# The clip of 21 rounded weight matrices, run on GpSimd in two halves instead of on VectorE

**Profile.** How to read it: one execution, slowest core, us unless ns; L and a number is a source line. 1 busy time by engine, 2 the same in 40 slices (tenths; PEclk the granted TensorE clock), 3 DMA queues, 4 the chain that set the end, 5 groups by cost and what they waited for, 6 DMA issues and landing times. The chain is left out here.

```text
span 571.7 us, 8342 instructions
## 1 busy us (share of the span) xinstructions
PE 360.6 (63%) x1956; PEld 196.8 (34%) x1982; DVE 451.1 (79%) x1113; ACT 366.1 (64%) x441; POOL 137.9 (24%) x126
## 2 busy tenths in 40 slices
PE   5910000000368367388534899989989999999970
PEld 2300000000144244256333455545534455554530
DVE  3899999999779879756786788878868888888850
ACT  3666657754466956755793777767757777787840
POOL 3000110100011011000024234445434554535222
PEclk9975555555597687779855999999999999999987
DMA  6955999997468978995044995766766355443422
GB/s 191 413 242 211 393 425 432 427 425 329 146 213 331 381 289 339 380 396 245 1 150 143 395 368 133 201 156 175 182 186 149 60 84 84 61 81 58 55 38 37
DMA packets 25141, 128.70 MB, mean 225 GB/s; under 512 B 3152, under 2 KB 3408, under 8 KB 16912
## 3 DMA queue, kind: packets, MB, share of 16 engines
q1 hardware_dynamic: 11328, 80.89, 36.7%
q0 software_dynamic: 11664, 43.14, 28.3%
q10 hardware_dynamic: 2112, 4.19, 2.0%
HBM read 86.10 MB, written 42.12 MB: 224 GB/s over the span
## 5 line engine op out<-in xcount | busy, mean ns | idle before, releaser
L642 PE MATMUL bank<-arena_w,arena 128*128 x610 | 141.5, 382 | 5.5 <-DVE arena L1258 3.4
L706 ACT ACTIVATE w_junk<-arena_w 128x4096 int8<-128x4096 f32 x24 | 86.7, 3613 | 54.3 <-DMA arena_w<-downT_in 24.6
L478 POOL DMA_INDIRECT out<-arena,tile_tokens x39 | 68.6, 1760 | 127.1 <-DMA out<-arena,tile_tokens 91.5
L642 PEld LDWEIGHTS bank<-arena_w,arena 128*128 128x128 bf16 x624 | 60.1, 98 | 71.0 <-issue 7.9
L1258 DVE TENSOR_TENSOR arena<-bank,arena 128x512 f32<-128x512 f32 x78 | 53.6, 687 | 28.5 <-ACT arena L820 28.5
L454 POOL DMA_DIRECT2D rounded_weights<-w_out x24 | 19.0, 796 | 231.0 <-DVE w_out L946 231.0
L662 PE MATMUL bank<-arena_w,arena 128*128 x300 | 72.7, 386 | 1.1 <-issue 0.4
L816 ACT ACTIVATE arena<-bank 128x512 f32<-128x512 f32 x78 | 46.6, 597 | 37.3 <-PE bank L642 37.3
L506 PE MATMUL bank<-abs_part,ones_f 128*128 (+1 forms) x48 | 11.6, 311 | 88.2 <-ACT w_junk L706 66.1
L997 DVE TENSOR_SCALAR_CACHE_REDUCE arena<-arena_w,now 128x512 f32<-128x512 f32 x80 | 54.6, 741 | 0.2
L470 POOL DMA_INDIRECT arena<-token_rows,tile_tokens x39 | 42.8, 1097 | 34.9 <-DVEq L1230 14.7
(11 more groups left out here) (208 smaller groups left out, 581.2 us busy)
## 6 DMA issues: line engine op xcount, KB each, us to landing
rounded_weights<-w_out POOLq DMA_DIRECT2D x24, 1024.0 KB, 11.3
arena_w<-gateT_in SPq DMA_DIRECT2D x8, 2048.0 KB, 9.1
arena_w<-upT_in SPq DMA_DIRECT2D x8, 2048.0 KB, 10.9
arena_w<-downT_in SPq DMA_DIRECT2D x8, 2048.0 KB, 11.6
arena_w<-rounded_weights SPq DMA_DIRECT2D x16, 1024.0 KB, 8.4
arena_w<-rounded_weights SPq DMA_DIRECT2D x16, 512.0 KB, 7.9
arena<-x_in SPq DMA_DIRECT2D x4, 1024.0 KB, 7.8
out<-arena ACTq DMA_DIRECT2D x4, 1024.0 KB, 8.7
```

The lines of the kernel that those rows point to most:

```text
L478: pool.indirect_dma_start(sums[:, :], bass.IndirectOffsetOnAxis(ap=tile_tokens[:, i:i + 1], axis=0), y_sb[i % 2], None, compute_op=ALU.add ...
L642: last = nc.tensor.matmul(bank[2 * hf + m][:, :], xT[par][:, k, :], slot_w[:, bass.ds(at + (m * WLEN + k * I + hf * 512), 512)], start=(k ...
L706: nc.scalar.activation(into, stage[s], ACT.Abs, accum_out=abs_part[:, bass.ds(k, 1)]).then_inc(s_abs, 1)
```

**Starting point.**

| what | value |
|---|---|
| time, median of 3 runs | 576.65 us (575.96 to 578.29) |
| the profiled execution's own time | 573.45 us |
| its span in the profile | 571.7 us |
| VectorE busy in the span | 451.1 us (79%) |
| ScalarE busy | 366.1 us (64%) |
| TensorE matmul busy | 360.6 us (63%) |
| GpSimd busy | 137.9 us (24%) |
| clip on VectorE, 128 x 4096 | 24 of them, 29.3 us, mean 1229 ns |

**Reference program.**

```python
def weight_quant(w):
    scale = 1.0 / jnp.maximum(jnp.mean(jnp.abs(w)), EPS)
    return jnp.clip(jnp.round(w * scale), -1.0, 1.0) / scale
...
sim = jnp.einsum('bhnd,bhmd->bnm', Q, K) / (jnp.sqrt(jnp.float32(d)) * H)
threshold = jax.lax.top_k(sim, k)[0][:, :, -1:]          # k = 153 of 512
A_learned = jax.nn.sigmoid(sim) * (sim >= threshold)
...
for e in range(E):
    y_e = expert_ffn(x, gate_w[e], up_w[e], down_w[e])   # bitlinear, relu squared, bitlinear
    out = out + combine[:, e:e + 1] * y_e
```

**Change tried.** GpSimd clips the first 21 matrices. For each it waits for the rounding, clips the int16 buffer in two halves of 2048 columns, waits for both, marks the matrix clipped, and then issues the store as before. VectorE's calls of `clip` for these 21 matrices are gone; the last three matrices are still clipped on VectorE.

```diff
+        s_halves = sem("clip_halves")
...
+            HALVES = 2
+            def clip(k):
+                s, turn = place_of(k)
+                pool.wait_ge(s_w8[s], turn + 1)
+                for half in range(HALVES):
+                    part = w_out[s][:, half * WLEN // HALVES:(half + 1) * WLEN // HALVES]
+                    pool.tensor_scalar(part.bitcast(BF16), part, 1.0, -1.0, ALU.min, ALU.max).then_inc(s_halves, 1)
+                pool.wait_ge(s_halves, HALVES * k + HALVES)
+                pool.engine_nop().then_inc(s_clipped[s], 1)
...
             for k in range(W_REST + 1):
+                clip(k)
                 keep(k)
...
                 count({0: lambda: weight_scale(k),
-                       TT // 2 + 1: lambda: (weight_scale(k + 1), rounded(k + 1, 1, j), clip(1, j)),
-                       TT - 3: lambda: clip(0, j),
-                       TT - 1: lambda: (weight_scale(k + 2), rounded(k + 2, 2, j), clip(2, j))})
+                       TT // 2 + 1: lambda: (weight_scale(k + 1), rounded(k + 1, 1, j)),
+                       TT - 1: lambda: (weight_scale(k + 2), rounded(k + 2, 2, j))})
...
                 weight_scale(k + 1, source=bank[6])
-                clip(0, ADJ_TURN + b)
                 rounded(k + 1, 1, ADJ_TURN + b)
-                clip(1, ADJ_TURN + b)
...
-                if b == 0:
-                    clip(2, LAST_TURN[2] - 2)
```

**After the run.** Change in run time: +1.6%.

| what | before | after |
|---|---|---|
| time, median of 4 runs each | 576.89 us | 585.22 us |
| ratio to before, 95% interval | 1 | 1.0159 (1.0095 to 1.0223) |
| the profiled execution's own time | 573.45 us | 584.7 us |
| its span in the profile | 571.7 us | 582.9 us |
| VectorE busy in the span | 451.1 us | 464.6 us |

The account below looks back on a forecast made before the run. The prediction took VectorE to bound the counting stage: of 14 us of clips taken off, 8 us come back, less 4 us of collisions, about 4 us gained, the adjacency stage giving nothing. It forecast 572.5 us, range 564 to 583 us.

Parts of the forecast that it names:

- VectorE bounds the counting stage and 14 us of clips leave its path: Counting stage: VectorE, busy 48.4 of 50 us, is the bound; 12 clips of about 1.15 us take 14 us off.
- The loads let VectorE get 8 us ahead: Counting stage: full DMA engines limit the gain; VectorE gets some 8 us ahead before it waits for data.
- The 3.8 us: Counting stage: the third matrix's scale is made 3.8 us after its sum was ready, which leaves VectorE room to get ahead.
- Collisions cost 1 us a round, 4 us in all: Counting stage: roundings or short threshold steps meeting a half clip wait up to 1.7 us; 1 us a round, 4 in all.
- The adjacency stage gives nothing, as VectorE waits there for TensorE anyway: Adjacency stage: VectorE waits 2.1 us for TensorE's sum in each batch, so its two clips come out of slack; no gain.
- The other side: GpSimd's clip far slower, or holds of 1.7 us or more at most of 42 halves; some 585 us, chance of slower 0.23.
- The earlier stores: Adjacency stage: stores issued earlier slow the loads on its path; named with the holds in the case of some 585 us.

**Why the prediction was wrong.**

The prediction was 572.5 us (564 to 583), 4 us faster; measured were 585.22 us, 8.3 us slower. The main cause of the measured outcome: while a half clip of GpSimd runs (1.89 us), VectorE's roundings, predicated copies, two-input operations and some small ones that meet it stand still until it ends, some of the roundings until the next half has ended too. And the time that VectorE saved was worth next to nothing. Three steps of the prediction failed: the 8 us gained in the counting stage were 1.4, the 4 us set against them for collisions were 8.0 of the stage's length, and the adjacency stage, put at nothing, lost 5.2 us. With GpSimd's clips taken out and nothing else put back, the kernel took 573.89 us (ratio 0.9975 to before, 0.9927 to 1.0024) instead of 1.0159. Their difference, 1.8% or 10.6 us, is the price of the clips on GpSimd; the 0.25% or 1.4 us by which that kernel was faster than before, within its uncertainty of nothing, is what taking them off VectorE was worth.

**VectorE bounds the counting stage and 14 us of clips leave its path.** The 13.8 us left VectorE, but not the path. VectorE was busy 96% of the stage before, and that was read as its being the only bound. A second chain stood just behind it: load, magnitudes on ScalarE, sum on TensorE, scale, rounding, next load. With no clip on either engine, VectorE waited 13.1 us for the sums in the stage, where it had waited for none before.

**The loads let VectorE get 8 us ahead.** This is the first term that was mis-sized: with no clip on either engine it got 1.4 us ahead (stage end 140.4 against 141.8 us). The 8 us were not added up from rows. The 3.8 us that stood beside them, by which the third matrix's scale came after its sum, run from the start of the sum's matmul; from its end they are 3.3 us. The prediction took the unused DMA rate of the first 50 us (331 GB/s against 428) as room. That room was not used: in the run without clips the DMA engines moved 320 GB/s between 40 and 90 us, and 391 between 90 and 135, and between 62 and 120 us those engines were busy for 96 to 100% of the time at 379 to 413 GB/s. A load starts only once the rounding in its buffer is done, so free rate early in a stage can't be drawn ahead. The bytes matter as well: with half of each of the 12 matrices stored, the stage ended 6.6 us sooner, at 133.8 us.

**Collisions cost 1 us a round, 4 us in all.** The mechanism was right, as was nearly the length of a half clip, estimated at 1.7 us from GpSimd's iota (an instruction that writes a counting sequence) and measured at 1.89. The prediction named both the roundings and the short threshold steps, but its 1 us a round is less than one meeting of 1.7 us among the six half clips of a round. There were more. In each round two predicated copies of 32 columns met both halves of the third matrix's clip, 1.92 and 1.94 us instead of 0.20 and 0.19, over four rounds 13.8 us; the stage's eight roundings grew from 18.8 to 27.0 us, 8.2 us more. Two of them were held for 1.9 us though only 0.25 us of a half was left, since the other half went first. That is 22 us of holds, 5.5 us a round, less 13.8 us of clips and the 1.2 us of waits for stores that ended: 7 us, and the stage came out 6.6 us longer than before, 8.0 us longer than with no clip on either engine. With the clip of the third matrix held back until the steps were over, the copies were at 0.20 us and the stage ended at 142.0 us instead of 148.4; the roundings then waited 8.6 us for stores.

**The adjacency stage gives nothing, as VectorE waits there for TensorE anyway.** It took 5.2 us more, and another 3.2 us went before the router. The prediction saw 2.1 us of wait in each batch as slack for the clips' removal (the trace of before has 12.9 us in the four batches, but only 0.8 in the last), and didn't ask where the new work would fall. It falls on the masking, which TensorE's next products need: four tiles took 5.65 to 6.01 us instead of 2.74 in three of the four batches, and the two small steps that make the norm's coefficients 1.85 and 1.83 us instead of 0.17; the second of them accounts for 1.7 of the 3.2 us, and the cause of the other 1.5 is open. With those clips moved behind the masking and the coefficients, the kernel took 577.73 us (ratio 1.0049), 6.3 us less than 1.0159 gives. Moving the third matrices' clips as well gave 575.55 us, ratio 1.0019 (0.9981 to 1.0057): no different from before. So the collisions of the adjacency stage are shown in the kernel's time. How much the counting stage's are worth there is not shown, since with it moved alone the kernel took 582.26 us (ratio 1.0179, 1.0101 to 1.0257) though its stage was 6.4 us shorter.

**The other side.** The prediction named a hold at most of the 42 halves as the strongest way to slower and priced it at 585 us, which is what came, with a chance of 0.23. It had the mechanism; that the number fits is in part luck, as it was not added up from terms, and GpSimd's clip was not far slower than the iota suggests (1.89 against 1.7 us). The earlier stores, which it put beside it, are not the main cause: with GpSimd's arithmetic taken out they are issued as early or earlier, and the kernel took 573.89 us.

On the holds, the Trainium skill, "SBUF — State Buffer", section "Who interferes with whom", says that VectorE and GpSimd share a pair of ports which one instruction takes for its whole length, and that VectorE needs it in its two-port modes and when it reads two inputs from SBUF. By that rule, the trace agrees: `scalar_tensor_tensor` (748 to 1335 ns) and the rounding (2351 to 3034 ns) were held, while the scan that writes its accumulator stayed at 740 ns. It also says that the loser blocks fully, and this case agrees: a copy of 0.20 us took 1.92 beside a half of 1.89 us and 0.49 beside a piece of a quarter of the columns, 0.60 us long. Which instruction goes next is another matter: twice a rounding that had started 0.2 us before GpSimd's second half still went after it.

**What to carry to other kernels.**

Before work moves from VectorE to GpSimd, list the VectorE operations that will run beside it in each stage, and charge each kind that can be held with at least the rest of the GpSimd instruction it meets, as one queued behind it can go first: a chain of tiny steps pays more than a long scan that isn't held, and where the steps depend on one another, smaller GpSimd instructions hold more of them for less each (here 11.3 us in place of 22 in the stage, but 9.9 us of other waits came up and the kernel still took 582.24 us). An engine busy 96% of a stage is not proof that taking work off it shortens the stage; remove the work without putting it anywhere (here 13.8 us of work gave 1.4 us) and see which wait appears. Where the move is wanted all the same, start the other engine's instruction after the steps that it would hold: here one wait for the masking and one for the coefficients brought back 6.3 of the 8 to 9 us.

**What the runs showed of the hardware.**

- The predicated copy of 128 x 32 elements is held by a GpSimd clip to that clip's end (0.20 to 1.92 us), `max` and the batch statistics are not: one `max` and three statistics that started while a clip ran took 675 and 677 to 695 ns, beside 680 before, and the 24 scans that did took 730 to 743 ns.
- The hold goes both ways. Two half clips that met a rounding took 5.78 us instead of 3.76, with the rounding between them, and a store issue took 1.91 us instead of 0.53.
- GpSimd's clip of 2048 columns from int16 to bfloat16 took 1.89 us, 0.92 ns a column; VectorE's of 4096 took 1.23 us, 0.30 ns a column.
- A held VectorE instruction is not always let in when the GpSimd instruction it met ends. Two roundings of 2.35 us took 4.27 us as the second half went ahead of them, and with eight pieces of 0.60 us one took 4.54 us.
- The expert stage, which no edit but that of the half stores touches, varied between 250.8 and 256.1 us from trace to trace.
